# Thirteen stores of gathered source rows, issued by SyncE instead of GpSimd

## What was changed

GpSimd no longer issues the 13 stores; SyncE does, at fixed places of its own list. Its loop over the 12 turns of loads is written out; ahead of the loads of position `it` it issues the stores `n` for which `SAVE_AHEAD[n] == it`, each behind a wait for the gathers of its chunk. Buffers, gathers and the waits of GpSimd for landed stores are as before.

```diff
@@ -434,8 +434,11 @@
                 load_stack(sp, k, c, c).then_inc(landed[c], 16)
             sp.wait_ge(clipped, 1)
             sp.dma_start(k.rel_tab.rearrange("(b q) e -> q b e", b=2), k.rel_clip[:, :, :]).then_inc(rel_stored, 16)
-            with sp.Fori(0, NIT - 1) as it:
-                for c in range(RC):
+            for it in range(NIT):
+                for n in range(NIT):
+                    if SAVE_AHEAD[n] == it:
+                        save_rows(sp, k, n, stash_landed, stash_saved)
+                for c in range(RC if it + 1 < NIT else 0):
                     sp.wait_ge(edge_mm, nth(it * QR + c * QC + QC - 1))
                     load_stack(sp, k, c, it * RC + RC + c).then_inc(landed[c], 16)
             sp.wait_ge(edge_mm, nth(NQ - 1))
@@ -867,32 +870,31 @@
...
-    def save(n, i, times):
-
-        c = stash_place(i)
-        pool.wait_ge(landed[c], times * (16 * CT))
-        pool.sem_inc(turns, 1)
-        pool.dma_start(k.stash_tab[:, ds(n, 1), :].rearrange("p a w -> p (a w)"),
-                       k.gathered[:, c * CT:(c + 1) * CT, :].rearrange("p t d -> p (t d)")).then_inc(saved[c], 16)
-
     for i in range(GC):
         gather(i, i)
-        if i >= 1:
-            save(i - 1, i - 1, 1)
     with pool.Fori(1, NIT // GC) as it:
         for i in range(GC):
 
             pool.wait_ge(saved[stash_place(i)], it * 16)
             pool.sem_inc(turns, 1)
             gather(it * GC + i, i)
-            save(it * GC + i - 1, (i - 1) % GC, it + 1 if i else it)
     for n in range(NIT - NIT % GC, NIT):
         pool.wait_ge(saved[stash_place(n)], n // GC * 16)
         gather(n, n)
-        save(n - 1, n - 1, (n - 1) // GC + 1)
-    save(NIT - 1, NIT - 1, (NIT - 1) // GC + 1)
     for c in range(1, RC):
         pool.wait_ge(saved[c], stash_uses(c) * 16)
+
+
+def save_rows(sp, k, n, landed, saved):
+
+    c = stash_place(n)
+    sp.wait_ge(landed[c], (n // GC + 1) * (16 * CT))
+    sp.dma_start(k.stash_tab[:, n, :], k.gathered[:, c * CT:(c + 1) * CT, :].rearrange("p t d -> p (t d)"))\
+      .then_inc(saved[c], 16)
+
+
+
+SAVE_AHEAD = (0, 0, 0, 1, 3, 5, 7, 9, 11, 12, 12, 12, 12)
```

## The computation

```python
x, src, dst, edge_attr_4, edge_weight = _rec_inputs()
...
    def _mlp(h, W, b, gamma, beta):
        h = jax.nn.relu(h @ W + b)
        mu = jnp.mean(h, axis=0)
        var = jnp.mean(jnp.square(h - mu), axis=0)
        return gamma * (h - mu) * jax.lax.rsqrt(var + EPS) + beta
    node_feat = _mlp(x, W_node, b_node, g_node, beta_node)
    edge_feat = _mlp(edge_attr, W_edge, b_edge, g_edge, beta_edge)
    row, col = (edge_index[0], edge_index[1])
    message = jnp.concatenate([x[row], x[col], edge_feat], axis=1)
    message = _mlp(message, W_msg, b_msg, g_msg, beta_msg)
    agg = jax.ops.segment_sum(message, col, num_segments=node_feat.shape[0])
    return agg + node_feat
```

## Baseline

| what | us |
| --- | --- |
| time, median of 3 runs (3026.66 to 3038.53) | 3038.05 |
| profiled execution, its own time | 3031.4 |
| its span | 3029.7 |
| GpSimd busy in the span | 2172.5 |
| TensorE busy in the span | 2674.6 |
| first matmul of the edge stage starts | 160.36 |
| its last matmul, before 24 products that keep TensorE busy, ends | 286.2 |
| first message product of turn 0 starts | 310.75 |
| TensorE idle before the second chunk of turn 0, until 339.61 | 11.90 |
| TensorE and GpSimd busy, of 100 us, from 800 to 900 us | 96.78 and 75.96 |

### Its profile

One profiled execution on the slowest core, in us unless ns is written; L12 is line 12 of the kernel. 1 busy time (PEld: TensorE's weight loads), 2 busy tenths in 40 slices (PEclk: granted clock), 3 DMA queues, 4 the chain that ended last, 5 costly groups with the idle time before them and its releaser, 6 DMA issues. The chain is left out here.

```text
span 3029.7 us, 67042 instructions
## 1 busy us (share of the span) xinstructions
PE 2674.6 (88%) x20859; PEld 2132.4 (70%) x20859; DVE 2011.9 (66%) x6629; ACT 667.7 (22%) x1356; POOL 2172.5 (72%) x2299
## 2 busy tenths in 40 slices
PE   5687699999999979888999899988998998889998
PEld 4422588888888867777777777777777777677776
DVE  5599367777777766666666666666666666666666
ACT  3397244444444442100000000003000000000000
POOL 4777777777777717777777777774777777777774
PEclk7555799999999969999999999997999999999998
DMA  6444444444444422222222222222222222222222
GB/s 162 126 126 123 114 114 113 106 114 114 106 114 114 106 56 48 46 47 47 46 47 46 49 49 47 47 43 70 51 46 47 46 46 47 50 47 47 47 46 55
DMA packets 167771, 220.67 MB, mean 73 GB/s; under 512 B 101034, under 2 KB 109454, under 8 KB 167406
## 3 DMA queue, kind: packets, MB, share of 16 engines
q0 software_dynamic: 73840, 120.91, 19.2%
q1 hardware_dynamic: 93582, 97.36, 10.9%
q10 hardware_dynamic: 112, 0.22, 0.0%
HBM read 192.10 MB, written 26.22 MB: 72 GB/s over the span
## 5 line engine op out<-in xcount | busy, mean ns | idle before, releaser
L1280 POOL DMA_INDIRECT gathered<-gather_tab,src_stage x1456 | 1388.5, 954 | 533.9 <-issue 531.8
L1374 PE MATMUL bank<-work 128*128 128x288 bf16 x5096 | 729.0, 306 | 89.7 <-DVE work L1415 89.7
L1374 PEld LDWEIGHTS bank<-work 128*128 128x128 bf16 x5096 | 527.1, 106 | 252.6 <-DVE work L1415 49.7
L1374 PE MATMUL bank<-work,hot_more 128*128 128x288 bf16 x5096 | 670.0, 288 | 33.2 <-DVE hot_more L1415 30.5
L950 POOL DMA_INDIRECT gathered<-gather_tab,src_stage x585 | 561.9, 960 | 179.1 <-issue 176.0
L1374 PEld LDWEIGHTS bank<-work,hot_more 128*128 128x128 bf16 x5096 | 498.2, 100 | 164.1 <-DVE hot_more L1415 32.6
L1415 DVE TENSOR_SCALAR hot_more<-src_rows,node_cols 128x512 bf16<-128x512 int16 x1274 | 397.4, 381 | 71.2 <-issue 58.3
L1327 ACT COPY src_stage<-src_cols 128x16 int32 (+1 forms) x104 | 21.2, 204 | 1730.7 <-DMA gathered<-gather_tab,src_stage 1730.7
L1415 DVE TENSOR_SCALAR work<-src_rows,node_cols 128x512 bf16<-128x512 int16 x1274 | 393.1, 378 | 0.7
L1389 PEld LDWEIGHTS bank<-work,gathered 128*96 128x96 f32 x3328 | 323.4, 164 | 87.0 <-issue 59.1
L1389 PE MATMUL bank<-work,gathered 128*96 128x42 f32 x3328 | 333.4, 252 | 54.6 <-DMA gathered<-gather_tab,src_stage 38.2
(11 more groups left out here) (187 smaller groups left out, 2653.2 us busy)
## 6 DMA issues: line engine op xcount, KB each, us to landing
gathered<-gather_tab,src_stage POOLq DMA_INDIRECT x2249, 2.5
work<-rel_tab SPq DMA_DIRECT2D x52, 512.0 KB
work<-edge_tab SPq DMA_DIRECT2D x104, 144.0 KB
far<-in_src_by_quad SPq DMA_DIRECT2D x56, 256.0 KB, 3.4
stash_tab<-gathered POOLq DMA_DIRECT2D x13, 768.0 KB, 3.6
gathered<-stash_tab SPq DMA_DIRECT2D x13, 768.0 KB
gather_tab<-rows SPq DMA_DIRECT2D x36, 192.0 KB
work<-p_tab SPq DMA_DIRECT2D x208, 23.6 KB
```

What stands on the lines that cost most here:

```text
L1280: pool.indirect_dma_start(k.gathered[:, t, :], None, k.gather_tab, bass.IndirectOffsetOnAxis(ap=k.src_stage[:, t:t + 1], axis=0))\
L1374: ins = pe.matmul(k.bank[2 + j][:, 0:NS * D], k.hot_blocks[i % 2][:, b, j * P:(j + 1) * P], k.parts[:, block, :, :].rearrange("p s d -> p ...
```

## Forecast, written ahead of the run

GpSimd's chain of gathers was taken as the bound: a fourth chunk 27 us late, less nine stores of 0.57 us, starts the pass 21 us late. Forecast 3057 us, range 3042 to 3071; slower 0.75.

## Timing with the edit

New time over old: 1.0075, so slower.

The changed kernel took 3055.4 us (median of 6 runs, 3047.82 to 3061.11) against 3033.54 us of the kernel before (median of 6 runs): a ratio of 1.0075, 95% interval 1.0055 to 1.0094, so about 22 us slower. The profiled execution after has a span of 3054.2 us, 24.5 us more than the one before.

What follows compares the result with a forecast made beforehand.

Steps and rivals of the forecast that it cites:

- The chain of gathers bounds the message pass: GpSimd's gathers, issued without a gap while other engines wait, set the time from about 50 us to the pass's end.
- The gain of some 7 us: On GpSimd, 13 store issues of 0.57 us leave the chunks of gathers, some 7 us off its chain.
- The hold of 27 us: GpSimd's fourth chunk waits for the first store, behind rel_tab's on SyncE: begins near 140 instead of 113.17, 27 us late.
- The sum of 21 us at the start of the pass: Late fourth chunk, less nine saved stores of 0.57 us: the message pass starts near 355.5, 21 us late.
- The time of 3029 us: Strongest way to faster: fourth chunk not held, only the 7 us count, 3029 us; chance of faster 0.06.
- TensorE's late start: TensorE begins its first chunk of the pass near 362; the lag of a few us is made up from slack.
- SyncE's first load of the pass: SyncE waits for the last chunk of gathers before this load: 350 us in place of 298.96.
- the case that the late start counts: Strongest way to more: TensorE's 38 us of later start aren't made up, 3076 us; no chance of its own given.
- the later stores are placed no later than they are needed: On SyncE's list, stores after the first three hold up no chunk of gathers; no size given.

## Review

### Why the prediction was right in its sum

**The main cause, stated outright.** SyncE works its list in order, and the first of the 13 stores stood behind its store of rel_tab, issued at 138.75 us; it went out at 139.13 us, where GpSimd had issued it at 90.23. GpSimd's fourth chunk of gathers (a chunk is 16 gathers into one buffer) needs the buffer which that first store frees. It waited 26.82 us for it where it had waited for nothing. GpSimd's gathers are the chain that sets the end of the message pass, so the delay stayed: the first gather of the pass came at 358.57 in place of 334.26 us, the last at 1101.61 in place of 1073.06. With a like wait of 23.5 us put alone into the kernel before, stores left on GpSimd, that kernel took 3058.74 us against 3035.56 (ratio 1.0068, interval 1.0039 to 1.0098). With the first two stores moved up to 79.11 and 96.08 us in the changed kernel, all still on SyncE, it took 3037.42 us (ratio 0.9994, interval 0.9978 to 1.0009).

**The chain of gathers bounds the message pass: held.** I read this from GpSimd issuing without gaps while ScalarE waits for gathered rows. The 585 gathers of the pass took 738.8 us before, 743.0 after and 740.4, 739.7 and 741.3 in three test kernels (GpSimd held alone, SyncE late alone, two stores earlier). Wherever the first one started, the last one followed at nearly the same distance, and from 420 us to the end of the pass GpSimd waited in none of the five kernels longer than 0.3 us at a time.

**The gain of some 7 us: held in the trace.** The forecast was that GpSimd is rid of 13 issues of 0.57 us. A chunk that took 21.31 us from opening to opening (135.02 to 156.33) took 20.68 after (164.33 to 185.01). From the fourth chunk to the pass the chain is 7.1 us shorter, where the sum of the prediction had 5.6 for that stretch. Most of the rest lies at its end: from the last gather ahead to the first of the pass it took 7.4 us in place of 8.8. The Trainium skill, in "Perfetto Trace Analysis", section "DMA Optimizations", says that where descriptor generation is the bottleneck, spreading DMAs over the engines that can issue them may help. The trace agrees as far as the 7.1 us go; they were a quarter of what the place of the first store cost.

**The hold of 27 us: held.** The forecast was that the fourth chunk waits for a first store issued right behind rel_tab's and landing 5 us later. Measured from the first gather, the fourth chunk started 26.7 us later than before, and the store landed 4.5 us after its issue. A store's record is short against its landing: the last one of the kernel before ended at 329.55, and what it released came at 332.72, 3.17 us later. The Trainium skill says why, in "Perfetto Trace Analysis", section "DMA Instruction — SWDGE (GPSIMD)": the reported end of such a DMA is when its descriptors are written, not when the data has moved. This row agrees.

**The sum of 21 us at the start of the pass: 19.6 by the trace, 21.9 by the medians** (3055.4 less 3033.54). The forecast of 3057 us doesn't follow from it as it stands: 21 us on the median then at hand, 3038.05, are 3059, and on the median of all six runs, 3033.54, they are 3054.5. So that 3057 came within 2 us of the measured 3055.4 is in part luck; the 21 us against the 21.9 of the medians is the fair comparison. The time of 3029 us, which the prediction gave if only the 7 us counted, is likewise 2 us short of its own working (3038.05 less 7).

**TensorE's late start isn't paid: held.** Its first message product was forecast near 362 and came at 366.48, of which 4.7 us are the later first gather of that execution. Two steps on the way missed and made up for each other: SyncE's first load of the pass was forecast at 350, with the last chunk's gathers, but came at 357.30, behind the last stores and two further loads; and from that load to the product it took 9.2 us, where it had been 11.8 before. TensorE was to be done with its first chunk near 380, about when the second chunk's rows land: the last of its 16 products started at 379.09, and ScalarE, which waits for those rows, went on at 383.88 without a wait. The prediction's price for the case that the late start counts, 38 us, has no working; its own start near 362 was 51 us later than the 310.75 of before. With SyncE made late alone, the first message product came at 346.09 in place of 310.75 and the kernel took 3029.57 us against 3035.56 (ratio 0.9986, interval 0.9968 to 1.0004). The head start was worth nothing since the second chunk's rows weren't there: before, TensorE stood 11.90 us and ScalarE up to 27.5 us ahead of that chunk.

**One sentence was too broad.** The prediction said that the later stores are placed no later than they are needed. In the changed kernel that was so, but only since the hold had made GpSimd late: with the first two stores moved up and that hold gone, the fourth store, issued at 168.78 us behind the loads of an edge turn, held the seventh chunk by 5.61 us. The list of places was in time only for a chain that was already late.

**What stays open.** That the 7.1 us count in the time isn't shown: the run that should show it spent 5.61 of them on the next hold. A list of places without any hold wasn't run.

### What to carry to other kernels

When a transfer moves to another engine's list, its cost is the place it gets there, not its issue: find the row of what stands ahead of it and compare that with when the freed buffer is next needed. Do this for each transfer of the list, and again after each hold is taken out, as the next one appears only then. The largest new idle time needn't be the cause: TensorE's 60.55 us cost nothing that a run shows (with SyncE alone made late in the kernel before, TensorE stood 41.97 us and the kernel took 3029.57 us against 3035.56), and GpSimd's 26.82 us were enough for all of the loss, so look for the engine that others wait for in the long stretch behind.

### What the runs showed of the hardware

The same store of 768 KB landed a median of 3.6 us after its issue where GpSimd issued it (3.6 to 6.9), and 6.5 us (3.4 to 7.5) on SyncE's queue in the changed kernel. The prediction had allowed 5 us there in place of about 4, and the first one took 4.5; why the median is longer stays open, as no run separates the queue from what else was moving. From the lists of DMA issues, before and after:

```profile
stash_tab<-gathered POOLq DMA_DIRECT2D x13, 768.0 KB, 3.6
```

```profile
stash_tab<-gathered SPq DMA_DIRECT2D x13, 768.0 KB, 6.5
```

The start of the first gather, ahead of which the kernel before, the changed one and the three test kernels have the same work, was 46.6, 51.3, 50.0, 49.2 and 42.8 us. This spread of 8.5 us lies ahead of all that was changed. Distances along the chain (from the first gather to the first of the pass 287.65 us in the kernel before, and 287.03 with only SyncE made late, where nothing on the chain differed) were steadier than times from the start of the span, and it was in them that a term of 7 us could be read.
